# Layers of causal attention: projections and first pass joined in one block, four PSUM banks for the projections

### What does this kernel compute?

```python
q = (x @ Wq).reshape(b, t, h, d) * scale        # d ** -0.25, k likewise; t = 2048, h = d = 16
v = (x @ Wv).reshape(b, t, h, d)
dot = jnp.einsum('bqhd,bkhd->bhqk', q, k)
dot = jnp.where(causal[None, None], dot, -jnp.inf)
attn = jax.nn.softmax(dot, axis=-1)
out = jnp.einsum('bhqk,bkhd->bqhd', attn, v).reshape(b, t, h * d)
...
q = jnp.concatenate([q_c, _apply_rope(q_e, cos, sin)], axis=-1)   # layer 1, k likewise
```

### Which lines change?

`project` is gone; its work is the opening of `attend`. `Opening.walk` is one order that every engine follows: x and the turns of group 0 first, then the other turns alternating with v, and the slots that come ahead of step 0 spread between those jobs, from the 8th (layer 0) or the 6th (layer 1) of them on. The projections use four banks in place of eight, slots the other four. `BURST` becomes 20000. The scratch of the projections lies in the second stack, so the fixed rows of that stack are copied only after the opening. In layer 1 GpSimd takes over one of the two rotation products, with two `vbuf` buffers in place of three; in layer 0 ScalarE copies q and k to SBUF from group 1 on and GpSimd subtracts. ScalarE takes all of v. The weights for q and k are loaded ahead of x's chunks 1 to 3. The 48 stack loads of group 0 are issued as 24 (products 0 to 2 of all heads), then 24 (products 3 to 5).

```diff
-    STEP_COST, BURST, LOAD_LENGTH = 300, 6500, 160
+    STEP_COST, BURST, LOAD_LENGTH = 300, 20000, 160
...
-            project(k, layer, xT, parts, values, stacks)
-            attend(k, ATTENTION[layer], parts, values, o, stacks, wo, k["a"]["L0_attn_Wo" if layer == 0 else "L1_attn_Wc"])
+            attend(k, layer, xT, parts, values, o, wo, k["a"]["L0_attn_Wo" if layer == 0 else "L1_attn_Wc"], inner)
...
+    BANKS = 4
+    def __init__(self, rot, plan):
+        self.rot = rot
+        turns = NG * NCH
+        self.turns = turns
+        first = sum([[("x", 2 * c), ("x", 2 * c + 1), ("turn", c)] for c in range(NCH)], [])
+        late, v = [("turn", t) for t in range(NCH, turns + self.lag)], [("v", i) for i in range(NT // 2)]
+        rest = []
+        while late or v:
+            rest += late[:1] + v[:1]
+            late, v = late[1:], v[1:]
+        if not rot:
+            rest += [("w", i) for i in range(KT)]
+        slots = [("slot", m) for m in plan.steps_slots(-1)]
+        before = self.JOBS_BEFORE[rot]
+        self.walk, taken = first + rest[:before], 0
+        rest = rest[before:]
+        for i, job in enumerate(rest):
+            to = (i + 1) * len(slots) // (len(rest) + 1)
+            self.walk += slots[taken:to] + [job]
+            taken = to
+        self.walk += slots[taken:]
...
+    JOBS_BEFORE = (7, 5)
...
+        rbuf = early(2, CH)
+        if rot:
+            wqk, wv = k["wqk1"], k["wv1"]
+            tab, turned, vbuf, raw = early(2, T), early(2, CH), early(2, CH), early(2, CH)
...
+                    load_x(0)
+                    for t in range(KT):
+                        for i, n in enumerate("qk"):
+                            sp.dma_start(wqk[:, t, :, i * 64:i * 64 + 64],
+                                         a[f"L0_attn_W{n}"][t * P:(t + 1) * P, :].rearrange("p (g n) -> p g n", g=NG))\
+                                .then_inc(S["w_in"], 16)
+                    for c in range(1, NCH):
+                        load_x(c)
...
+                for part in ("high", "mid", "low"):
+                    sp.wait_ge(S[part], NCH)
+                sp.wait_ge(S["cleared"], 2)
+                sp.wait_ge(S["ones"], 2)
+                for j in range(GH):
+                    load_stack(sp, parts, stacks[0], plan.first_chunk, 0, j, S[f"first0_{j}"], range(2 * FIRST_PRODUCTS))
+                for j in range(GH):
+                    load_stack(sp, parts, stacks[0], plan.first_chunk, 0, j, S[f"stack0_{j}"],
+                               range(2 * FIRST_PRODUCTS, STACK_DMAS))
...
+                for part in ("mid", "low"):
+                    sp.wait_ge(S[part], turns)
+                sp.wait_ge(S["mm"], len(place))
+                for free, count in opening.all_freed:
+                    sp.wait_ge(S[free], count)
+                for r0, r1 in BETWEEN:
+                    for i in range(2):
+                        own = slice(r0, r1 if i else min(r1, MAX_ROW))
+                        c0 = 0 if i else plan.first_chunk
+                        sp.dma_start(stacks[1][i][own, c0:, :, :], stacks[0][i][own, c0:, :, :]).then_inc(S["between"], 16)
...
+                def take(u):
+                    pool.wait_ge(S["raw"], u + 1)
+                    if u >= 2:
+                        pool.wait_ge(S["high"], u - 1)
+                        pool.wait_ge(S["rest"], u - 1)
+                    g, cols = block(u)
+                    pool.tensor_tensor(vbuf[:, u % 2, :], raw[:, u % 2, :], tab[:, 0, cols], ALU.mult).then_inc(S["take"], 1)
+                    pool.wait_ge(S["take"], u + 1)
+                    pool.wait_ge(*S.at(opening.freed[place["turned", u]]))
+                    pool.tensor_tensor(vbuf[:, u % 2, :], vbuf[:, u % 2, :], turned[:, u % 2, :], ALU.add)\
+                        .then_inc(S["v"], 1)
+                def rest(u):
+                    g, cols = block(u)
+                    pool.wait_ge(S["full"], u - NCH + 1)
+                    pool.wait_ge(S["high"], u + 1)
+                    pool.wait_ge(S["mid"], u - 1)
+                    pool.wait_ge(S["low"], u - 1)
+                    pool.tensor_tensor(rbuf[:, u % 2, :], full[:, u % 2, :], parts[:, g, 0, cols], ALU.subtract)\
+                        .then_inc(S["rest_pool"], 1)
+                def low(u):
+                    g, cols = block(u)
+                    pool.wait_ge(*rest_done(u))
+                    pool.wait_ge(S["mid"], u + 1)
+                    pool.tensor_tensor(parts[:, g, 2, cols], rbuf[:, u % 2, :], parts[:, g, 1, cols], ALU.subtract)\
+                        .then_inc(S["low"], 1)
...
+                    bank = job_bank("qk", u)
+                    if not rot and u == 0:
+                        pe.wait_ge(S["w_in"], 16 * 4)
+                    if g == 0:
+                        for i in range(KT):
+                            pe.wait_ge(*S.at(opening.freed[place["x", KT * u + i]]))
+                    for t in range(KT):
+                        ins = pe.matmul(bank, wqk[:, t, g, :], xT[:, t, cols], start=(t == 0), stop=(t == KT - 1))
+                    ins.then_inc(S["mm"], 1)
...
+                    if m == 0:
+                        pe.wait_ge(S["masks"], 2)
+                    if n % plan.per_group == 0:
                         for j in heads:
-                            pe.wait_ge(S[f"stack{g}_{j}"], 16 * 2 * NS)
+                            if g == 0:
+                                pe.wait_ge(S[f"first0_{j}"], 16 * 2 * FIRST_PRODUCTS)
+                                if plan.whole_items:
+                                    pe.wait_ge(S[f"stack0_{j}"], 16 * 2 * (NS - FIRST_PRODUCTS))
+                            else:
+                                pe.wait_ge(S[f"stack{g}_{j}"], 16 * 2 * NS)
...
+                for what, i in opening.walk:
+                    if what == "x":
+                        turn_x(i)
+                    if what == "turn" and live(i):
+                        project_qk(i)
+                    if what == "turn" and rot and live(i - 1):
+                        turn_pairs(i - 1)
+                    if what == "v":
+                        project_v(i)
+                    if what == "w":
+                        turn_w(i)
+                    if what == "slot":
+                        first_pass(i)
+                for free, count in opening.all_freed:
+                    pe.wait_ge(S[free], count)
+                for j in range(GH):
+                    pe.wait_ge(S[f"stack0_{j}"], 16 * 2 * (NS - FIRST_PRODUCTS))
...
+                def raw_out(u):
+                    act.wait_ge(S["mm"], place["qk", u] + 1)
+                    if u >= 2:
+                        act.wait_ge(S["v"], u - 1)
+                    act.copy(raw[:, u % 2, :], ps[:, place["qk", u] % Opening.BANKS, :]).then_inc(S["free_act"], 1)
+                    act.wait_ge(*S.at(opening.freed[place["qk", u]]))
+                    act.sem_inc(S["raw"], 1)
+                def high(u):
+                    g, cols = block(u)
+                    dst = parts[:, g, 0, cols]
+                    if rot:
+                        act.wait_ge(S["v"], u + 1)
+                        act.copy(dst, vbuf[:, u % 2, :]).then_inc(S["high"], 1)
+                        return
+                    bank = ps[:, place["qk", u] % Opening.BANKS, :]
+                    act.wait_ge(S["mm"], place["qk", u] + 1)
+                    if u < NCH:
+                        if u == 0:
+                            act.wait_ge(S["tables"], 2)
+                        act.activation(dst, bank, ACT.Identity, scale=qscale).then_inc(S["high"], 1)
+                        return
+                    if u >= NCH + 2:
+                        act.wait_ge(*rest_done(u - 2))
+                    act.activation(full[:, u % 2, :], bank, ACT.Identity, scale=qscale).then_inc(S["free_act"], 1)
+                    act.wait_ge(*S.at(opening.freed[place["qk", u]]))
+                    act.sem_inc(S["full"], 1)
+                    act.copy(dst, full[:, u % 2, :]).then_inc(S["high"], 1)
+                def mid(u):
+                    g, cols = block(u)
+                    act.wait_ge(*rest_done(u))
+                    act.copy(parts[:, g, 1, cols], rbuf[:, u % 2, :]).then_inc(S["mid"], 1)
...
+                    if what == "turn" and rot:
+                        if live(i):
+                            raw_out(i)
+                        if live(i - 2):
+                            high(i - 2)
+                        if live(i - 3):
+                            mid(i - 3)
+                    elif what == "turn":
+                        if live(i):
+                            high(i)
+                        if live(i - 1):
+                            mid(i - 1)
+                        if i == NCH:
+                            factors()
+                    if what == "v":
+                        v_out(i)
+                    if what == "w":
+                        w_out(i)
...
```

(210 more changed lines are left out.)

391 lines of the change are left out of this document (114 added, 277 removed).

### What did one profiled run look like?

One profiled execution on the slowest core, in us unless ns is written; L12 is line 12 of the kernel. 1 busy time (PEld: TensorE's weight loads), 2 busy tenths in 40 slices (PEclk: granted clock), 3 DMA queues, 4 the chain that ended last, 5 costly groups with the idle time before them and its releaser, 6 DMA issues. The chain is left out here.

```text
span 1321.8 us, 19316 instructions; the slowest of 8 cores (1304.0 to 1321.8 us)
## 1 busy us (share of the span) xinstructions
PE 1148.2 (87%) x6391; PEld 486.2 (37%) x6454; DVE 882.6 (67%) x1751; ACT 737.0 (56%) x1644; POOL 252.4 (19%) x254
## 2 busy tenths in 40 slices
PE   6778999999999998777988897999883799879987
PEld 3512222223222224664442221322232355655556
DVE  4699988888887652995669874988402576236643
ACT  4326677677777785524523666767861366226641
POOL 4300000002000001123830000100013442243311
PEclk9959999999999999977877889989996799989999
DMA  4524003101300001102231203030003200220000
GB/s 110 101 38 83 1 1 67 31 2 33 65 1 2 1 1 65 37 0 64 50 53 33 42 4 70 2 69 6 0 18 107 52 1 13 81 78 10 1 21 20
DMA packets 55741, 47.55 MB, mean 36 GB/s; under 512 B 20364, under 2 KB 51680, under 8 KB 55264
## 3 DMA queue, kind: packets, MB, share of 16 engines
q1 hardware_dynamic: 55642, 46.32, 15.6%
HBM read 20.24 MB, written 0.66 MB: 16 GB/s over the span
## 5 line engine op out<-in xcount | busy, mean ns | idle before, releaser
L830 ACT ACTIVATE probs<-banks 128x512 f32<-128x512 f32 (+3 forms) x1088 | 496.5, 515 | 254.9 <-PE banks L800 219.6
L876 DVE TENSOR_REDUCE chunk_max<-banks 128x2 f32<-128x1024 f32 x320 | 377.0, 1219 | 74.7 <-PE banks L757 73.2
L800 PE MATMUL banks<-stack_q,stack_k 128*128 128x512 bf16 (+3 forms) x1025 | 301.6, 347 | 14.3 <-ACT probs L830 11.9
L777 PE MATMUL banks<-probs,values 128*17 128x512 f32 (+3 forms) x2176 | 243.2, 520 | 2.4 <-ACT probs L830 1.8
L757 PE MATMUL banks<-stack_k,stack_q 64*128 64x512 bf16 (+5 forms) x992 | 203.8, 384 | 46.2 <-DVE chunk_max L876 16.5
L721 POOL TENSOR_SCALAR_AFFINE_SELECT probs<-probs 128x512 f32<-128x512 f32 x88 | 56.0, 637 | 724.4 <-ACT probs L830 724.4
L800 PEld LDWEIGHTS banks<-stack_q,stack_k 128*128 128x128 bf16 x1088 | 87.8, 97 | 280.7 <-ACT probs L830 191.7
L870 DVE CUSTOM_DVE_ANT_0 masked_scores<-banks,wide_mask 128x384 f32<-128x384 f32 x192 | 112.0, 620 | 31.5 <-PE banks L757 25.4
L757 PEld LDWEIGHTS banks<-stack_k,stack_q 64*128 64x128 bf16 (+1 forms) x992 | 49.8, 94 | 201.3 <-issue 85.2
L1477 PE MATMUL banks<-wqkv,hT 128*128 128x512 f32 x132 | 67.7, 658 | 2.6 <-issue 1.6
L1609 ACT ACTIVATE probs_l<-probs_l,nmax 128x256 f32<-128x256 f32 x80 | 40.0, 500 | 52.4 <-DVE nmax L1733 52.2
(11 more groups left out here) (191 smaller groups left out, 1300.0 us busy)
## 6 DMA issues: line engine op xcount, KB each, us to landing
stack_k<-parts SPq DMA_DIRECT2D x192, 64.0 KB, 2.3
stack_q<-parts SPq DMA_DIRECT2D x96, 64.0 KB, 2.3
stack_q<-parts SPq DMA_DIRECT2D x96, 32.0 KB, 2.0
wqkv<-in_L_ffn_wqkv SPq DMA_DIRECT2D x6, 512.0 KB, 19.3
w<-in_L_ffn_w SPq DMA_DIRECT2D x8, 320.0 KB, 3.3
x_tok<-in_L_attn_x SPq DMA_DIRECT2D x4, 512.0 KB, 7.9
rope<-in_c_rope SPq DMA_DIRECT2D x1, 2048.0 KB, 9.2
xpos<-in_c_xpos SPq DMA_DIRECT2D x2, 768.0 KB, 4.9
```

The lines of the kernel that those rows point to most:

```text
L777: ins = pe.matmul(ps[32 * j:32 * j + VW, PV, off:CH], values[:, kt, g * GH + j, :], probs[:, s % PROBS, j, off:CH], start=(kt == 0), stop= ...
L800: pe.matmul(ps[:, SCORE + q % SCORE_BANKS, off:CH], sk[:, kt // TPC, j, (kt % TPC) * P:(kt % TPC + 1) * P], sq[:, c, j, off:CH], start=Tru ...
L830: act.activation(probs[:, s % PROBS, j, off:CH], ps[:, SCORE + q % SCORE_BANKS, off:CH], ACT.Exp)\
L876: dve.tensor_reduce(chunk_max[:, n % 2, j0:j0 + 2, i, cc], banks, AX.X, ALU.max)\
```

### How long did it take before?

| what | before |
|---|---|
| time, median of 3 runs | 1316.61 us (1310.31 to 1319.29) |
| profiled execution, slowest core's span | 1321.8 us |
| spans of the 8 cores | 1304.0 to 1321.8 us |
| TensorE, VectorE, ScalarE, GpSimd busy | 87%, 67%, 56%, 19% |
| layer 0: first projection matmul (transpose of x) | 7.85 us |
| layer 0: first of the 48 stack loads issued | 27.37 us |
| layer 0: first slot, first matmul of the second pass | 61.60 us, 81.87 us |
| layer 1: first transpose of x | 607.61 us |
| layer 1: last rotation matmul begins, v begins | 661.92 us, 663.05 us |
| layer 1: first slot, first matmul of the second pass | 681.26 us, 703.72 us |

### What did the forecast say?

VectorE was taken to bound the first pass and the second pass's first steps, TensorE later. From 1316.6 us, 17 less in layer 0 and 8 more in layer 1 gave 1308 us, range 1288 to 1332.

### Did it help?

Run time went up by 2.8%.

The changed kernel takes 1354.26 us (median of 4 runs, 1348.9 to 1356.31) against 1314.92 us for the kernel before in the same comparison: a ratio of 1.0283, 95% interval 1.0246 to 1.0321, some 37 us slower. The profiled execution's slowest core has a span of 1355.1 us.

A forecast was written before the change was run, and what follows sets the result against it.

The forecast's parts named there:

- a gain of 17 us in layer 0: Layer 0: second pass begins some 5 us earlier and the 43 us behind it shrink to about 31; together 17 us less.
- a loss of 8 in layer 1: Layer 1: second pass begins near 726 rather than 704, the 56 us behind shrink to about 40; about 8 us more.
- layer 0: begin of the second pass: Layer 0's opening: second pass begins some 5 us earlier, with slots beside projections and waits of about 7 us for loads.
- layer 0: from there to layer 1: Layer 0's second pass: 43 us become about 31, from twelve fewer slots, less TensorE idle time and a higher clock.
- layer 1: from its first transpose to the second pass: Layer 1's opening: a wait for stack loads, then 55 to 60 us of work; second pass near 726 rather than 704.
- layer 1: from there to the local attention: Layer 1's second pass: 56 us shrink to about 40, from twelve fewer slots (7 us), 5.7 idle and some clock.
- TensorE standing from about 641 to 668 us: Layer 1, before its first slot: TensorE, in order, waits for 36 of 48 stack loads; 48 take 31 us to issue.
- The room that the prediction counted on: Beside the projections: VectorE has room for about twelve more slots, 15 us of its work, over about 35 us in layer 0.
- Both waits for loads in layer 0: Layer 0's opening: waits of about 7 us for the stack loads before the second pass.
- layer 1's first load 5 us later than before: Layer 1's stack loads start near 643, five us later than before, as GpSimd's turn grows.
- GpSimd's turn: GpSimd's work per turn of the projections in layer 1: grows from 1.6 + 1.2 to about 4.4 us.
- The prediction's other side: Whole kernel: 1333 us, from low clock behind layer 1's stall, engines waiting on one another, layer 0's load waits; slower 0.18.

### Why was the prediction wrong?

It forecast 1308 us, 0.6% faster, in a range of 1288 to 1332; the kernel takes 1354.26 against 1314.92, 2.8% slower. It named a gain of 17 us in layer 0 and a loss of 8 in layer 1; measured, by the medians of the eight cores' profiles, are losses of 3.9 and 29.0. By its terms (us, minus is time saved):

| term | forecast | measured |
|---|---|---|
| layer 0: begin of the second pass | -5 | +15.2 (93.3 against 78.1) |
| layer 0: from there to layer 1 | -12 | -11.3 (516.9 against 528.2) |
| layer 1: from its first transpose to the second pass | +22 | +36.2 (132.8 against 96.6) |
| layer 1: from there to the local attention | -16 | -7.2 (298.8 against 306.0) |

Its two terms for layer 1 make 6, where it wrote "about 8": a slip of 2 us that decides nothing.

**The main cause of the loss: TensorE stands 32.06 us idle before layer 1's first slot.** TensorE works in program order. The changed order puts the first slot after only 5 of the 23 jobs that follow group 0's turns, while that slot needs 36 of the 48 stack loads, issued one behind another at 0.64 us each, and 18 jobs that need no load stand behind it. With the slot put after 19 jobs and nothing else changed, the ratio fell from 1.0283 to 1.0116, 22 us. With 12 fewer loads ahead of it the stall fell by 7.67 us and the layer by 6.4.

This step the prediction had: it foresaw TensorE standing from about 641 to 668 us, 27 us. The stall was real and its size nearly right. The forecast failed in what it set against the stall, and in how much else comes later with it.

**What failed first: hiding thirteen more slots of each layer beside the projections.** The prediction let layer 0's second pass begin 5 us earlier, with the slots "spread over about 35 us of projections", where VectorE has room. It began 15.2 us later. With only BURST at 6500 again it began at 78.3 us in place of 93.3: thirteen slots cost 15.0 us, 1.15 each, and gave back 10.3 behind. They were not hidden. On core 6 the stretch from the first slot to the second pass took 50.87 us with them and 34.67 without, 16.2 more, and VectorE, which reads a slot in up to 1.22 us, was busy 32.33 and 16.98 us in it, 15.4 more. The room that the prediction counted on was there, 18 us of idle VectorE, and was still there with the thirteen slots added. With them, 9.7 us of it lie in the 14.4 us behind the first wait for loads, where TensorE, waiting once more and slow, brought only four slots. No run separates that from the order of slots and projections.

The giving back, forecast at about 12 us, held; the beginning was off by 20. Besides the 15.0 us of the slots, 4.1 go to the order of x: with the eight transposes ahead of the turns, on top of the small burst and layer 1's later slots, layer 0's second pass began at 74.7 us in place of 78.8.

Both waits for loads in layer 0 were priced, at 7 us in all (measured 6.7), but not what they do to the clock: in the 14.4 us behind the first of them it was 0.64, and three groups of projection matmuls in it took 3.64, 3.78 and 2.77 us in place of 1.89, 1.88 and 1.89, 4.5 us more.

The Trainium skill says of this, in "TensorE: Matmul & The Clock Gate", Part 1, section "What's actually happening", that "the default state is throttled, and activity releases the throttle". The trace agrees: 2.4 GHz ahead of the wait, 1.2 GHz behind it until the matmuls had run on.

**Second: when layer 1's loads begin, and how long the work behind the stall takes.** The prediction put layer 1's first load 5 us later than before, for GpSimd's longer turn, and named no delay for layer 0's. By the medians of the cores they came 11.7 and 6.7 us later (42.2 against 30.5 us after layer 1's first transpose, 33.8 against 27.1 from the start in layer 0). GpSimd's product, moved back to VectorE, accounts for 3.7 us in layer 1. Most of the rest it missed: x and turns alternate by chunk, so each of four turns waits for its x to leave PSUM, 6.8 us of idle TensorE in layer 0 and 6.4 in layer 1. With all of x transposed first, on top of two other edits, layer 1's loads began 6.6 us earlier. Behind the stall the remaining turns, v's and slots took 64.0 us on core 6 (from 680.13 to 744.13), where 55 to 60 were forecast.

**Third: what comes back in layer 1.** It expected 16 us back behind the second pass's start; 7.2 came. No run tests this by itself, but the wait lists show where much of it went. TensorE's waits for loads between the second pass and the local attention sum to 11.8 us by the median of the cores, against 4.2 in the kernel before; on core 6 they are, in the changed kernel and in the one before:

```profile
PE banks L765 <- DMA second_stacks<-parts: 7.8, 2, 6.1
PE banks L765 <- DMA stack_k<-parts: 4.2, 2, 3.7
...
PE banks L757 <- DMA stack_k<-parts: 3.8, 2, 3.1
PE banks L800 <- DMA stack_q<-max_rows: 0.9, 1, 0.9
```

The longest, 6.14 us to 770, is for group 1's loads. They are issued from 6.3 us behind the beginning of the second pass (750.48 and 744.13) in place of 2.8 (705.21 and 702.41), and the fixed rows of the second stack are copied only now, just ahead of them. With the slots after 19 jobs and BURST at 6500 the waits for loads sum to 5.9 us.

**What held.** GpSimd's turn was forecast at 4.4 us and is 3.9, and it does not set the pace of the turns that alternate with v: with the slots out of the way TensorE runs turn after turn of 4.30 us without a gap (1.72 for q and k, 0.86 for the rotation, 1.72 for v).

**Closing the sum.** With the slots after 19 jobs and BURST at 6500 the joined block takes as long as the kernel before, ratio 1.000 (0.9965 to 1.0035). So the loss is the place of layer 1's first slot, 22 us, and the larger burst, the remaining 15, taken out in this order. Taken out alone, with the stall still there, the burst was worth 7 us by the middle of an interval that reaches zero, and 6.7 by the profiles. It also follows that joining the blocks as such brought nothing that shows; with x transposed first as well the ratio was 0.996 (0.9913 to 1.0008), which may be a small gain and is not resolved. The four banks and two buffers were not tried by themselves.

The prediction's other side was 1333 us, on the ground that the clock stays low behind layer 1's stall, that banks and buffers make the engines wait on one another, and that layer 0's waits for loads eat its gain. Behind the stall the clock did not stay low: one group of v took 3.62 us, and the 64 us had 0.93. Layer 0's waits did cost, but what was missing was larger: thirteen slots that cost the opening 15.0 us there.

### What carries over to other kernels?

Before work with a far-off input is woven into an engine's program, count when that input is there, in issues of the queue that brings it, and count how much independent work stands ahead of it in program order; what is placed behind it waits too. Idle time of the engine that does the work is not room for it unless the engine ahead in the chain can bring the work in that time. Work moved ahead of a stage is free only where something else fills the same time: compare what one piece costs where it goes (1.15 us here) with what it cost where it was (0.79, 10.3 us for thirteen). Price each stall twice, once for its length and once for TensorE's clock behind it.

### What did the runs show of the hardware?

- Behind a wait of 3.36 us TensorE came back at 1.2 GHz: eight matmuls took 3.64 us in place of 1.89, and the 14.4 us from there, with a second such wait in them, were granted 0.64.
- In the kernel before, layer 1's projections (605 to 681 us) had a granted clock of 0.80 on six cores and 0.95 on the other two; the four matmuls of a turn took 2.28 us on core 4. In the changed kernel they took 1.88 on core 6, at 1.00 in the 7 us ahead of the stall. The stretches differ in order and in idle time, and no run shows which of it sets the clock.
- A queue's issue time can be most of the cost of loads. Each of these lands 2.3 us after its issue, but 48 of them took 30.8 us to issue, with the DMA engines busy 28% of the time during the stall, and the first slot waited for the 36th. The Trainium skill, "DMA: Bandwidth & Descriptors", section "Issuing engines are not separate DMA queues", has it that issuing from several engines saves only the time to initiate a DMA, "which is usually small relative to the DMA itself". The trace has 0.64 us of issue beside 2.3 to landing for one load, over a quarter; for a train on one queue the issue is what counts. No run issued them from a second engine.
- GpSimd's sum of two f32 tiles of 128x512 took 1.58 us on average in the kernel before and 1.31 in the changed one, with other work on VectorE beside it. What makes the difference was not tested.
